# Feature-major attention with four column groups, the two softmaxes mixed on POOL, and turned tiles copied by DVE

## What was changed

Q and K are projected with features on the partitions (the weight is the stationary operand, 256 tokens move), their columns reordered on the host, so that rotation is one multiply on DVE and two 256-column-by-128 sums on POOL and no tile is turned or split in high and low parts. K stays in place (`kr`); Q is copied by 16 small DMAs a batch into a buffer with zeros (`qm`), so that a score contracts 32 rows, 16 of them zero, now in plain fp32. The mix goes from DVE to POOL, as a multiply and an add of 512 columns each for both heads. DVE instead of ACT copies the turned mix. P times V has V (32 columns) as the stationary operand and the turned mix as the moving one, four heads into four 32-column groups of the array, once every two slots; the result has features on the partitions and is copied by ACT and turned back by PE once in eight slots. The lag grows to 5 slots.

```diff
@@ attention_phase: buffers @@
-        stack = sb("stack", [P, UN, 4, 16], F32R)
-        qk = [sb(f"qk{i}", [P, 2, HEADS, SEQ], F32R) for i in range(2)]
+        tables, tables_loaded = sb("tables", [P, 4, SEQ]), sem("tables_loaded")
+        mul = sb("mul", [P, 2, 2, SEQ])
+        xr = sb("xr", [P, 2, 2, SEQ])
+        qm = [sb(f"qm{i}", [P, 2, 2, 2, SEQ]) for i in range(2)]
+        kr = [sb(f"kr{i}", [P, 2, 2, SEQ]) for i in range(2)]
-        DT = sb("DT", [P, 2, 2, 2, P])
+        DT = sb("DT", [P, 2, QUAD, 2, P])
+        OT = sb("OT", [P, LEN])
@@ sync @@
+                def part(b, par):
+                    for t in range(2):
+                        sp.wait_ge(s_xr, (b * 4 + (2 * t + 1)) * 2)
+                        for i in range(P // 16):
+                            rows = slice(16 * i, 16 * i + 16)
+                            sp.dma_start(qm[par][rows, i % 2, t], xr[rows, t]).then_inc(s_qm[t], 16)
@@ gpsimd @@
-                        nc.gpsimd.tensor_tensor(xr[:, x], mulc[:], muls[:], ALU.add).then_inc(s_xr, 1)
...
-                            nc.gpsimd.tensor_tensor(out, bc(src[:, ms], 2, 2), bc(stack[:, ms, 0].bitcast(F32), 2, 2),
-                                                    ALU.subtract).then_inc(s_lo, 1)
+                    nc.gpsimd.tensor_tensor(out[:, 0], mul[:, 0, 0], mul[:, 1, 1], ALU.subtract).then_inc(s_xr, 1)
+                    nc.gpsimd.tensor_tensor(out[:, 1], mul[:, 0, 1], mul[:, 1, 0], ALU.add).then_inc(s_xr, 1)
...
+                def slot(c, par, j):
+                    last = behind(c, par, j, 1)
...
+                        pool.wait_ge(s_small, ml * 2 + 2)
+                        pool.wait_ge(s_t, ml + 1)
+                        nc.gpsimd.tensor_tensor(D[:, l2], E[:, l2, :, 1], bc(mixw[:, l2], 2, SEQ), ALU.mult).then_inc(s_mul, 1)
+                        pool.wait_ge(s_mul, ml + 1)
+                        nc.gpsimd.tensor_tensor(D[:, l2], D[:, l2], E[:, l2, :, 0], ALU.add).then_inc(s_d, 1)
@@ vector @@
-                    V_.tensor_tensor(mulc[:].rearrange("p (s h d) -> p s h d", s=2, d=16), src,
-                                     bc(bc(cos, 1, HEADS), 1, 2), ALU.mult)
-                    ms = muls[:].rearrange("p (s h d) -> p s h d", s=2, d=16)
-                    V_.tensor_tensor(ms[:, 0], src[:, 1], bc(sin[:, 0:16], 1, HEADS), ALU.mult)
-                    V_.tensor_tensor(ms[:, 1], src[:, 0], bc(sin[:, 16:32], 1, HEADS), ALU.mult).then_inc(s_rm, 1)
+                    V_.tensor_tensor(mul[:], bc(src, 1, 2), bc(tables[:, 2 * x:2 * x + 2], 2, 2), ALU.mult).then_inc(s_rm, 1)
-                def evac(b, t, x, i, par):
...
-                    V_.tensor_copy(qk[par][:, x, 4 * i:4 * i + 4, t * P:(t + 1) * P], pK[:]).then_inc(s_qke, 1)
...
-                        for g in range(2):
-                            V_.scalar_tensor_tensor(D[:, l2, g], E[:, l2, g, 1], mixw[:, l2, g:g + 1], E[:, l2, g, 0],
-                                                    ALU.mult, ALU.add).then_inc(s_d, 1)
+                        for g in range(2):
+                            ins = V_.tensor_scalar(mixw[:, l2, g:g + 1], recips[:, u, h + g, 1:2], sums[:, l2, g, 0:1], lams[:, 3:4],
+                                                   ALU.mult, ALU.mult)
+                        ins.then_inc(s_small, 1)
+                    if turned:
+                        _, _, jt, mt = turned
+                        dve.wait_ge(s_t, mt + 3)
+                        dve.wait_ge(s_pv, turned[0] * (HEAD_PAIRS // 2) + (jt // 2 + 1))
+                        first = jt % 2 * 2
+                        V_.tensor_copy(DT[:, jt // 2 % 2, first:first + 2], pT[:]).then_inc(s_dt, 1)
@@ scalar @@
-                        A_.activation(DT[:, jt % 2], pT[:], ACT.Copy).then_inc(s_dt, 1)
+                    done = half_done(c, par, j, LAG_PV + 1)
+                    if done:
...
+                        A_.activation(OT[:], pOT[:], ACT.Copy).then_inc(s_ot, 1)
@@ tensor @@
-                        ins = T_.matmul((pq[:] if bank is None else bank), hc[:, f, t * P:(t + 1) * P], W[x][:, f],
-                                        start=(f == 0), stop=(f == FCH - 1))
+                            for s in range(2):
+                                ins = T_.matmul(out[:, s * SEQ:(s + 1) * SEQ], W[x][:, f, (2 * t + s) * P:(2 * t + s + 1) * P],
+                                                hc[:, f], start=(f == 0 and s == 0), stop=last, skip_group_check=True)
...
-                        ins = T_.transpose(pK[:, q], stack[:, m:m + 2].rearrange("p m r d -> p (m r d)"), identr[:])
...
-                            rows = slice(64 * g, 64 * g + 64)
-                            T_.matmul(pS[:, j % 2, g, s], qk[par][rows, 0, s * 8 + hp, u * P:(u + 1) * P],
-                                      qk[par][rows, 1, s * 8 + hp, :], start=(s == 0), stop=False, skip_group_check=True)
+                            at = 32 * (pair // 2 * 2 + g)
+                            T_.matmul(pS[:, j % 2, g, s], qm[par][at:at + 32, pair % 2, t, s, u * P:(u + 1) * P],
+                                      kr[par][at:at + 32, t, s], start=(s == 0), stop=False, skip_group_check=True)
...
+                    if done:
...
+                        for q in range(QUAD):
+                            ins = T_.transpose(pO[:, q * P:(q + 1) * P], OT[:, q * P:(q + 1) * P], cst("ident"))
...
-                        for g in range(2):
-                            for kt in range(2):
-                                cols = slice((h + g) * HD, (h + g + 1) * HD)
-                                ins = T_.matmul(pO[:, cols], DT[:, jt % 2, g, kt], Vb[:, pt, kt, cols],
-                                                start=(kt == 0), stop=(kt == 1))
+                        for kt in range(2):
+                            for i in range(QUAD):
+                                head = q * QUAD + i
+                                ins = T_.matmul(pOT[HD * i:HD * (i + 1), q * P:(q + 1) * P], Vb[:, pt, kt, head * HD:(head + 1) * HD],
+                                                DT[:, jt // 2 % 2, i, kt], start=(kt == 0), stop=(kt == 1), skip_group_check=True)
@@ plan @@
-LAG, HEAD_PAIRS = 3, HEADS
+LAG_PV, LAG, HEAD_PAIRS = 3, 5, HEADS
+QUAD, HALF = 4, HEADS // 2
-    chunks=((1, 3, 4, 4), (8, 10, 11, 11), (14, 16, 17, 17), (23, 25, 26, 26), (28, 30, 32, 32), (35, 37, 38, 38)),
+    chunks=((0, 1, 3, 4), (8, 9, 11, 12), (16, 17, 19, 20), (24, 25, 27, 28), (32, 33, 35, 36), (40, 41, 43, 44)),
-    read=(6, 12, 21, 27, 33, 39),
+    read=(6, 13, 21, 30, 37, 45),
```

More of the change, by code:

```diff
@@ L38, in const_table @@
     parts["group"] = (p[:, None] // 16 == p[None, :] // 16) * (1.0 / 16)
[L39 to L48, removed]
     row = lambda v: np.broadcast_to(np.asarray(v, np.float64), (P, len(v)))
@@ L65, in const_table, with rope_table @@
     return np.ascontiguousarray(np.concatenate(list(parts.values()), 1).astype(np.float32))
+def rope_table():
+    inv = np.float32(1.0) / np.power(np.float32(10000.0), np.arange(0, 32, 2, dtype=np.float32) / np.float32(32))
+    ang = np.arange(SEQ, dtype=np.float32)[:, None] * inv[None, :].astype(np.float32)
+    cos, sin = np.cos(ang), np.sin(ang)
+    scaler = np.float32(32) ** np.float32(-0.5)
+    tables = [np.tile(a.T, (8, 1)) * f for f in (scaler, np.float32(1)) for a in (cos, sin)]
+    return np.ascontiguousarray(np.stack(tables, 1).astype(np.float32))
 class Steps:
@@ L361, in attention_phase @@
         pT = pb("pT", [P, 2, 2, P])
-        pK = ctx.enter_context(nc.psum_tensor("b_pK", [P, 4, P], F32R))
+        pOT = pb("pOT", [P, LEN])
         pO = pb("pO", [P, LEN])
         wkv_loaded, lam_loaded, setup = [sem("wk_loaded"), sem("wv_loaded")], sem("lam_loaded"), sem("setup")
[L369 to L372, removed]
+        s_hc, s_qkv, s_rm, s_xr, s_zero = (sem(n) for n in ("hc", "qkv", "rope_mul", "roped", "q_zeroed"))
+        s_qm = [sem(f"q_parted{t}") for t in range(2)]
+        s_v = sem("v_evac")
+        s_scores, s_max, s_exp, s_small, s_mul, s_d = (sem(n) for n in ("scores", "max", "exp", "small", "mix_mul", "mixed"))
+        s_t, s_dt, s_pv, s_ot, s_back, s_y = (sem(n) for n in ("mixed_t", "mixed_t_evac", "pv", "pv_evac", "pv_back", "y"))
         def first_bank(t, x):
@@ L403, in behind, with half_done @@
             return (c, par, j, c * HEAD_PAIRS + j) if j < HEAD_PAIRS else None
+        def half_done(c, par, j, lag):
+            done = behind(c, par, j, lag)
+            if done and done[2] % HALF == HALF - 1:
+                return done[0], done[2] // HALF, done[0] * 2 + done[2] // HALF
+            return None
         def pieces(table, c, j):
@@ L408, in pieces, with by_batch @@
             return [table.get((j, place), ()) if more else () for place in (START, MID, END)]
+        def by_batch(engine, of):
+            of(0, 0)
+            with engine.Fori(0, BATCH // 2 - 1) as i:
+                of(i * 2 + 1, 1)
+                of(i * 2 + 2, 0)
+            of(BATCH - 1, 1)
```

(172 more changed lines are left out.)

53 lines of the change are left out of this document (18 added, 35 removed).

## The program it belongs to

```python
b, s, e = x.shape                      # 8, 256, 512
hd = e // H                            # H = 16 heads of 32
q, k, v = jnp.split(x @ w_qkv.T, 3, axis=-1)
q, k, v = (to_heads(q), to_heads(k), to_heads(v))
q = apply_rope(q, cos, sin); k = apply_rope(k, cos, sin)     # halves of 16: x1*c - x2*s, x2*c + x1*s
q1, q2 = jnp.split(q, 2, axis=-1); k1, k2 = jnp.split(k, 2, axis=-1)
lam = jnp.exp(jnp.sum(lq1 * lk1)) - jnp.exp(jnp.sum(lq2 * lk2)) + 0.8
add_mask = jnp.triu(jnp.ones((s, s)), k=1)                   # +1 above the diagonal
def sdpa(qh, kh):
    return softmax(qh @ kh.T * hd ** -0.5 + add_mask) @ v
out = sdpa(q1, k1) - lam * sdpa(q2, k2)
```

## Baseline

| | us |
|---|---|
| median of 3 executions (lowest, highest) | 1744.38 (1737.38, 1749.91) |
| the profiled execution, own time | 1748.62 |
| its span | 1746.8 |
| busy in the span: PE, DVE | 1347.7 (77%), 1302.1 (75%) |
| busy in the span: ACT, POOL | 720.9 (41%), 740.8 (42%) |
| start of the first scores, by the timeline | 282.28 |

### Its profile

How to read it: one execution, slowest core, us unless ns; L and a number is a source line. 1 busy time by engine, 2 the same in 40 slices (tenths; PEclk the granted TensorE clock), 3 DMA queues, 4 the chain that set the end, 5 groups by cost and what they waited for, 6 DMA issues and landing times. The chain is left out here.

```text
span 1746.8 us, 31583 instructions
## 1 busy us (share of the span) xinstructions
PE 1347.7 (77%) x7366; PEld 944.1 (54%) x7367; DVE 1302.1 (75%) x2635; ACT 720.9 (41%) x2018; POOL 740.8 (42%) x662
## 2 busy tenths in 40 slices
PE   0044457999899899989588772599999999999565
PEld 0034424666566566669355440377777777777222
DVE  7999925878778778886578782477777777777487
ACT  3344413656556665666122220133333333333233
POOL 7466522212212122210147674466666666666100
PEclk9998568989989989995599995699999999999798
DMA  3000010000000000000100010477877876776696
GB/s 93 0 1 0 0 50 0 2 1 2 2 1 2 3 1 2 1 1 1 59 25 24 24 25 1 164 245 265 271 246 258 272 244 224 239 271 232 256 395 238
DMA packets 51809, 180.75 MB, mean 103 GB/s; under 512 B 14656, under 2 KB 15553, under 8 KB 49410
## 3 DMA queue, kind: packets, MB, share of 16 engines
q1 hardware_dynamic: 21314, 101.80, 17.1%
q0 software_dynamic: 30400, 77.84, 13.0%
HBM read 211.73 MB, written 50.95 MB: 150 GB/s over the span
## 5 line engine op out<-in xcount | busy, mean ns | idle before, releaser
L578 ACT ACTIVATE b_E<-b_pS,b_negmax 128x256 f32<-128x256 f32 x512 | 235.9, 475 | 193.1 <-DVE b_negmax L484 192.7
L1445 PE MATMUL d_pG<-d_W,d_XT 128*128 x1280 | 305.1, 381 | 0.3 <-issue 0.2
L1445 PEld LDWEIGHTS d_pG<-d_W,d_XT 128*128 128x128 f32 x1280 | 231.7, 191 | 26.2 <-issue 1.0
L484 DVE TENSOR_REDUCE b_negmax<-b_pS 128x2 f32<-128x512 f32 x256 | 172.0, 672 | 70.3 <-PE b_pS L641 70.0
L1313 POOL DMA_INDIRECT d_X<-h,d_sourcec x168 | 163.6, 974 | 96.8 <-issue 71.5
L1322 POOL DMA_INDIRECT choices<-d_Y,d_destc x160 | 162.8, 1018 | 84.8 <-issue 72.5
L312 PE MATMUL a_ps<-a_G,a_U 128*64 128x32 f32 x1024 | 57.9, 294 | 161.3 <-DVE a_U L244 128.2
L426 POOL TENSOR_TENSOR b_xr<-b_mulc,b_muls 128x512 f32<-128x512 f32 x32 | 40.5, 1265 | 299.8 <-DVE b_muls L475 299.8
L1459 PE MATMUL d_pY<-d_W,d_interT 128*128 x320 | 165.1, 598 | 3.0 <-DVE d_Y L1281 2.4
L1271 DVE RECIPROCAL d_inter<-d_inter 128x128 f32<-128x128 f32 x160 | 152.5, 953 | 5.5
L870 POOL DMA_INDIRECT lists<-c_entryc,c_pos x128 | 127.2, 994 | 64.4 <-issue 49.5
(11 more groups left out here) (262 smaller groups left out, 2672.0 us busy)
## 6 DMA issues: line engine op xcount, KB each, us to landing
d_W<-in_w_experts SPq DMA_DIRECT2D x160, 768.0 KB
e_G<-choices SPq DMA_DIRECT2D x16, 2048.0 KB, 10.6
h<-y SPq DMA_DIRECT2D x16, 256.0 KB
out<-e_o SPq DMA_DIRECT2D x16, 256.0 KB, 9.9
d_X<-h,d_sourcec POOLq DMA_INDIRECT x168, 3.4
choices<-d_Y,d_destc POOLq DMA_INDIRECT x160
a_C<-in_c SPq DMA_DIRECT2D x4, 512.0 KB, 9.5
lists<-c_entryc,c_pos POOLq DMA_INDIRECT x128
```

The lines of the kernel that those rows point to most:

```text
L484: V_.tensor_reduce(negmax[:, j % 2, g], pS[:, j % 2, g], AX.X, ALU.max, negate=True).then_inc(s_max, 1)
L578: ins = A_.activation(E[:, j % 2, g, s], pS[:, j % 2, g, s], ACT.Exp, bias=negmax[:, j % 2, g, s:s + 1], accum_out=sums[:, j % 2, g, s:s + 1])
L1445: ins = T_.matmul(pG[:, u % 2, 0:2 * INTER], XT[:, u % 2, j * P:(j + 1) * P], W[:, bass.ds(at, 1), j * 2 * INTER:(j + 1) * 2 * INTER].rear ...
```

## Forecast, written ahead of the run

PE was taken to bound the attention; about -0.4 us a slot on PE, counted as 0.3 after waits, gives 38 us over 128 slots, plus some 6 us for the shorter start less a longer tail: 1702 us, range 1655 to 1765.

## Timing with the edit

Slower: a run takes 2.6% more time than it did.

The changed kernel takes 1788.09 us (median of 8 runs, 1785.46 to 1790.45) against 1743.78 us (8 runs): a ratio of 1.026, 95% interval 1.024 to 1.028. It is 44 us slower. The profiled execution took 1790.66 us with a span of 1788.8 us.

A forecast was written before the change was run, and what follows sets the result against it.

The forecast's parts named there:

- PE bounds the attention: Attention slots: PE is the limit, busy 90.7 of 100 us at clock 0.95, with DVE at 78.9 and POOL at 23.2.
- PE's work falls by about 0.4 us a slot: PE per slot: -0.56 - 0.68 + 0.57 + 0.1, with 0.1 to 0.2 for more projection instructions.
- The scores: PE's scores: from 0.43 us to about 1.0 us if the two heads' row groups overlap, held likelier, else 1.96 us.
- Turning the output back: PE turning the attention output back: adds under 0.1 us a slot.
- The two terms that PE gives up: PE per slot: turned tiles of Q and K, 0.56 us; P times V from 1.18 to 0.5 us, 0.68 less.
- the forecast's 0.1 to 0.2 for projections: PE per slot: more projection instructions add 0.1 to 0.2 us.
- POOL's load of about 3.2 us a slot: POOL per slot: two 512-column steps, 2.5 us, plus 0.63 us for half a rotation step more; under a 3.9 us slot.
- some of PE's gain turns into waits: POOL's two steps between exponentials two slots apart cost PE waits; 0.3 us a slot, 38 us, is taken as gain.
- The clock: PE in the attention where the change acts: granted clock of 0.95.
- The shorter start: Before the slots: a start without turned tiles gains some 6 us, less a longer tail.
- DVE is no limit: DVE per slot: gives up the mix, 1.07 us, and takes a copy of about 0.7 us.
- The strongest way to the other side: Scores' row groups do not overlap: 1.96 us, slot 4.8 us, kernel about 1800 us; slower by over 1% has chance 0.20.

## Review

### Why the prediction was wrong

The main cause of the 44 us: the turning of the mix on PE comes in program order one slot behind the mix and ahead of the next work, and POOL's two steps make that mix too late. With the same work on every engine, but everything behind the mix one slot later (four buffers for it instead of two), the changed kernel went from 1788.1 to 1715.0 us, and PE's wait for the mix from 72.1 to 0.6 us; the same edit on the kernel before gave nothing (1745.4 us against 1745.6). The waits cost more than themselves: that edit took 41 us of PE's idle time out of the slots and 47 us of its busy time too, with the same instructions, as its granted clock in them rose from 0.85 to 0.90. A second cause is the first projection piece of a batch ahead of slot 0's scores: PE stood up to 3.3 us for its input, 21.5 us in 7 batches. Moving that piece alone gave 1766.6 us; both edits gave 1674.1 us. Putting the mix back on DVE and nothing else gave 1741.4 us.

Point by point:

- PE bounds the attention. Right before the change (91 of 100 us busy), no longer after it (83): there a ring of waits does.
- PE's work falls by about 0.4 us a slot. The sign was right, the size about double. Busy time times granted clock between the first and the last scores gives an estimate of the work at full clock: 505.3 us at 0.91 in the kernel before, 457.6 us at 0.95 in the changed kernel with both edits, so 460 and 435 us, 0.2 us a slot. The scores came as forecast: 1.06 us from their start to the mask's, where 1.0 was forecast for row groups that overlap and 1.96 for ones that do not, against 0.43 us before. Turning the output back took 0.53 us once in eight slots. The two terms that PE gives up were read too large, as busy time of a group over 450 us, part of it at the lower clock and under the ends of other instructions, while the scores were read from start to start. From start to start at full clock the kernel before has 0.88 us a slot for P times V, not 1.18, and 0.46 us for the turned tiles of a slot, not 0.56 (the rows below). P times V now takes 0.57 us every two slots, 0.29 us a slot, where 0.5 was forecast; so it gave back 0.59 us and not 0.68. The sum is then -0.46 - 0.59 + 0.63 + 0.07, with the forecast's 0.1 to 0.2 for projections again about -0.2 us. With both edits the slots did become 0.39 us shorter each (501.6 instead of 551.6 us), the size of the forecast saving, but that is luck: about half of it is the clock.

```profile
520.92 0.53 PE L626 MATMUL b_pK<-b_identr,b_stack 128*128 128x128 f32 x4 [0.59 <-DVE b_qk L480]
521.38 0.50 PE L637 MATMUL b_pS<-b_qk 64*128 64x256 f32 x4
...
524.92 1.04 PE L677 MATMUL b_pO<-b_Vb,b_DT 128*128 128x32 f32 x8
525.80 1.96 PE L615 MATMUL b_pq<-b_wv,b_hc 128*128 128x512 f32 x4
```

- POOL's load of about 3.2 us a slot stays under the slot. Near: 1.04 and 1.26 us for the two steps, plus 0.73 us eight times a batch, 2.7 us a slot. Its busy share of 52% never limited, and with 69% it did not either in the fastest kernel.
- "The two steps stand between the exponentials of one slot and those two slots later, so some of PE's gain turns into waits", taken as 0.1 us a slot (0.4 less 0.3). This is the step that failed. It looked at the ring over ACT, which has two slots of time, and not at the one over PE: scores n, maxima n, weights n-1, POOL, turning of mix n-1, which stands in PE's program right behind scores n+1. Ahead of POOL lie about 3.3 us of that (580.12 to 583.38 us), POOL took 2.4 us (583.38 to 585.76) where DVE's two instructions took 0.88 us undisturbed, and PE stood 0.56 us a slot (72.1 us in 128). All its idle time in the slots grew from 46 to 97 us, 0.39 us a slot.
- The plan's new positions were not weighed at all. Position 0 instead of 1 for the first piece is one number in the diff, and made 3.3 us of standing in six of seven batches, 21.5 us in all.
- The clock was named as 0.95, and no term of the sum let it fall. From 500 to 600 us it was 0.90, and over all slots 0.85 instead of 0.91. PE ran at the lower level behind many of its waits: in the 12 us around one `hc` wait at 0.72, and the scores behind it took 2.01 instead of 1.06 us. In the 20 us windows from 400 to 740 us it was 0.83 to 0.91, where 12 of the 17 windows of the kernel before had 1.00. The last batch's slots ran almost wholly at the lower level in both kernels (0.52 over 70.0 us, before 0.54 over 54.7 us), but with everything behind the mix one slot later they did not (0.89 over 46.8 us); why isn't shown.
- The shorter start was taken as 6 us less a longer tail and was 26 us (first scores at 256.0 instead of 282.3 us). This helped, and hid part of the loss.
- DVE is no limit: right in the changed kernel (busy 55 of 100 us). With the wait for POOL gone, though, PE waited 30.3 us in all for DVE's copy of the turned mix, which ACT made before the change. That it matters where the mix goes was found only later: with both waits removed, the mix on DVE took 1732.1 us, 58 us more than on POOL, since PE's turning then waited for DVE's copy (58.8 us in all, with the mix on POOL 26.6).
- The strongest way to the other side was named as row groups that do not overlap, with 1800 us. The time came near to that figure by another way: the row groups did overlap.

What stays open: how the 58 us between the two places of the mix divide between DVE's load as such and the order of its instructions wasn't tried. That DVE and POOL get in each other's way explains little of it: 14 of the 128 mixes on DVE took 0.67 us longer, 9 us in all. A second PSUM buffer for the turned mix wasn't tried, nor was the copy left on ACT.

### What to carry to other kernels

When a step moves to a slower engine, don't stop at that engine's busy share. Write down the ring that the step lies on, with the place at which each in-order engine meets its result, and give it one more slot of lag and one more buffer if its latency exceeds the time to that place. A piece of look-ahead work ahead of the critical instruction of a slot must have its input ready by then; one position in a plan was worth 21 us alone and 41 us once the other wait was gone. Read both sides of a sum the same way: from start to start, at the same granted clock. A change that is slower may hold its forecast gain: here two small edits turned 44 us more than the kernel before into 70 us less.

### What the runs showed of the hardware

- Row groups: eight fp32 matmuls of 32 rows and 256 columns, in turn on two row groups and two PSUM banks, took 1.06 us, 0.13 us each, where a full-height one of 512 columns takes 0.49 us, so 0.245 us for 256. Column groups: sixteen of 32 output columns and 128 moving columns took 0.57 us, 0.036 us each. A full-height one of 512 columns at 0.49 us is 0.12 us for 128. So the rate is about 1.8 times for two row groups and 3.4 times for four column groups, which fits work side by side; no run put all of them on one group. The Trainium skill, "TensorEngine Tiling (Array Packing)", Key Properties, says that different tiles of the array can load weights and multiply in parallel; these numbers are in line with that.
- DVE and POOL: DVE's two mixing instructions, with two inputs in SBUF, took 0.88 us together where POOL was still, and 1.55 us where POOL's rotation sums (0.73 us) ran beside them. The Trainium skill, "SBUF — State Buffer", SBUF: two separate sides, says that a DVE operation with two SBUF inputs and a GpSimd operation that reads SBUF share a pair of ports as an exclusive lock; the trace agrees with that in kind: the 0.67 us more are about one POOL sum. With the mix on POOL, DVE has no such large instruction left.
- The granted clock fell behind some short waits of PE and not behind others. After 1.55 us of standing the turning at 585.81 us took 1.05 us to the next start, where 0.44 to 0.49 us is usual (windows of 580 to 592 us: 0.86); after 1.39 us of standing at 617.08 us the next start came 0.49 us later, at full clock. What made the difference isn't shown.
- PE stood 3.7 and 3.8 us (up to 440.92 and 601.45 us in the changed kernel) with no releaser in the profile. The two places are 160 us or two batches apart, where its loop over pairs of batches turns.
